# Masks in their own steps and wider tiles, shifts placed by transfers, and new engine orders in a decoder layer

## The diff under test

- The causal masks of ST leave the step X and become a step of their own (tm), placed earlier in the order. Masks use tiles of 64 by 64 in one pass, where they were tiles of 32 rows in two: 4 matmuls per mask set and not 8.
- From u = 2 on (6 of 8), the shifts are no longer added by two operations of VectorE. ScalarE copies the transposed maxima out (sh), and two transfers that it issues write 4 rows each into qT.
- x and ctx are loaded in eight transfers of half the size each; xT2 waits for xT0 and xT3 for xT1; the weights start after xT1, not after xT0.
- The maximum of the last sequence takes one reduction and one addition, with signed means from ScalarE; TensorE repeats 10 filling matmuls there and not 4. GpSimd writes the last rstd in two copies.
- In the feed-forward part, sq:1 stands ahead of mid and "total" ahead of "all" 2. All four orders are new.

```diff
-END_FILL, TAIL_FILL = 4, (6, 10)
+END_FILL, TAIL_FILL = 10, (6, 10)
...
 PE_ORDER = """
-q:0 ckv:0 keT q:1 k:0 k:1 veff SS:0:1 ckv:1 ckv:2 SS:2:3 k:2 wS:0 wS:1 V:0 M:0 SS:4:5 q:2 S:6 wS:2 k:3 X:7:0 V:1 X:8:1 M:1 X:9:2 wS:3 PV:0
-X:10:3 YT:0 wS:4 X:11:4 wS:5 PV:1 X:12:5 M:2 YT:1 X:13:6 PV:2 wS:6 X:14:7 YT:2 q:3 X:15:8 PV:3 q:4 X:16:9 YT:3 M:3 X:17:10 PV:4 wS:7 X:18:11
-V:2 YT:4 X:19:12 PV:5 X:20:13 M:4 YT:5 X:21:14 PV:6 V:3 X:22:15 YT:6 k:4 X:23:16 PV:7 ctxmax X:24:17 YT:7 M:5 X:25:18 PV:8 wS:8 X:26:19 YT:8
-wS:9 X:27:20 wS:10 PV:9 X:28:21 wS:11 YT:9 X:29:22 PV:10 M:6 X:30:23 YT:10 xoT X:31:24 PV:11 ST:25 YT:11 YY:26:27 M:7 PV:12 YY:28:29 YT:12
-PV:13 YY:30:31 YT:13 PV:14 PV:15 YT:14 YT:15 amax fp8 x2 ffn
+q:0 ckv:0 keT q:1 ckv:1 k:0 k:1 k:2 SS:0:1 ckv:2 veff SS:2:3 q:2 SS:4:5 M:0 wS:0 wS:1 wS:2 S:6 wS:3 q:3 tm:0 X:7:0 V:0 tm:1 X:8:1 tm:2 k:3
+X:9:2 tm:3 PV:0 M:1 X:10:3 YT:0 V:1 tm:4 X:11:4 wS:4 PV:1 tm:5 X:12:5 tm:6 M:2 YT:1 X:13:6 PV:2 wS:5 tm:7 X:14:7 YT:2 tm:8 V:2 X:15:8 tm:9
+wS:6 PV:3 X:16:9 tm:10 YT:3 M:3 X:17:10 PV:4 wS:7 tm:11 X:18:11 YT:4 tm:12 k:4 X:19:12 PV:5 q:4 tm:13 X:20:13 tm:14 YT:5 M:4 X:21:14 PV:6
+ctxmax tm:15 X:22:15 YT:6 tm:16 wS:8 X:23:16 PV:7 tm:17 X:24:17 M:5 YT:7 tm:18 X:25:18 tm:19 PV:8 X:26:19 V:3 YT:8 tm:20 X:27:20 tm:21 PV:9
+X:28:21 tm:22 M:6 YT:9 X:29:22 PV:10 tm:23 wS:9 X:30:23 YT:10 tm:24 wS:10 X:31:24 PV:11 ST:25 YY:26:27 YT:11 PV:12 M:7 PV:13 YT:12 YT:13
+YY:28:29 wS:11 YY:30:31 PV:14 PV:15 YT:14 YT:15 xoT amax fp8 x2 ffn
...
@@ ACT_ORDER, DVE_ORDER and POOL_ORDER, new strings alone @@
 ACT_ORDER = """
+q:0 ckv:0 keT q:1 ckv:1 k:2 ckv:2 veff wA:0 wA:1 wA:2 q:2 wA:3 wS:0 wS:1 wS:2 wS:3 q:3 ex:0 V:0 ex:1 k:3 wA:4 yT:0 ex:2 ex:3 V:1 wA:5 wS:4
+ex:4 yT:1 ex:5 sh:2 wA:6 ex:6 yT:2 wS:5 ex:7 V:2 ex:8 wS:6 yT:3 wA:7 ex:9 sh:3 ex:10 yT:4 wS:7 ex:11 wA:8 k:4 dist:0 yT:5 ex:12 q:4 ex:13
+sh:4 ex:14 yT:6 ex:15 cq1 wS:8 ex:16 yT:7 ex:17 sh:5 ex:18 yT:8 wA:9 ex:19 V:3 dist:1 ex:20 yT:9 ex:21 wA:10 sh:6 ex:22 yT:10 wS:9 ex:23
+wS:10 ex:24 yT:11 ex:25 ex:26 ex:27 sh:7 yT:12 yT:13 wA:11 dist:2 ex:28 wS:11 ex:29 ex:30 ex:31 yT:14 yT:15 xoT amax fp8 wF parts ffn
 """
 DVE_ORDER = """
+k:0 k:1 mx:0 mx:1 mx:2 mx:3 na:0 mx:4 ns:0 mx:5 mx:6 wL:0 wT:0 mx:7 wL:1 wT:1 na:1 mx:8 mx:9 ns:1 mx:10 wO:0 rd:0 yn:0 wU:0 mx:11 wO:1 na:2
+mx:12 rd:1 yn:1 mx:13 wU:1 wD:0 mx:14 wL:2 wO:2 rd:2 yn:2 mx:15 na:3 wT:2 mx:16 rd:3 yn:3 wD:1 mx:17 sta:0 mx:18 rd:4 yn:4 cmax:0 cmax:1
+mx:19 na:4 cmax:2 wU:2 far:0 mx:20 rd:5 yn:5 cmax:3 mx:21 ctxmax mx:22 wL:3 rd:6 yn:6 mx:23 na:5 wD:2 mx:24 cq1 rd:7 yn:7 mx:25 sta:1 mx:26
+rd:8 cq2 yn:8 mx:27 na:6 wT:3 mx:28 rd:9 yn:9 cq3 mx:29 wO:3 far:1 mx:30 wU:3 rd:10 yn:10 mx:31 na:7 wD:3 wL:4 wT:4 rd:11 yn:11 wO:4 wU:4
+wD:4 sta:2 rd:12 yn:12 rd:13 yn:13 own far:2 gs:0 gs:1 wL:5 wO:5 wT:5 wU:5 wD:5 rd:14 yn:14 rg:14 rd:15 yn:15 rg:15 gs:2 gs:3 sta:3 amax fp8
+ln2 x2 parts ffn
 """
 POOL_ORDER = """
+res:0 wC:0 res:1 rs:0 own wC:1 res:2 wC:2 res:3 rs:1 cq2 res:4 res:5 rs:2 res:6 xoT wC:3 rs:3 wC:4 wC:5 ln2 ffn
 """
 
 
...
-        return [("ST", st[2]), ("S", st[1])]
+        return [("S", st[1])]
+    if kind == "tm":
+        return [("ST", st[1])]
...
-        ident_h = sb("ident_h", [P, 2, P // ROWT, HALF], BF16)
-        mask_h = sb("mask_h", [P, 2, P // ROWT, HALF], BF16)
-        maskT_h = sb("maskT_h", [P, 2, P // ROWT, SEG - 2, HALF], BF16)
+        ident_h = sb("ident_h", [P, 2, HALF], BF16)
+        mask_h = sb("mask_h", [P, 2, HALF], BF16)
+        maskT_h = sb("maskT_h", [P, 2, SEG - 2, HALF], BF16)
...
+        def shifts_read(u):
+            return (shift_done, 2 * (u + 1)) if u < PLACED else (shift_copied, u + 1 - PLACED)
+        def shifts_in_place(u):
+            return (shift_done, 2 * (u + 1)) if u < PLACED else (shift_landed[u % 2], 32 * ((u - PLACED) // 2 + 1))
...
-            for b in range(1, B):
+            sp.dma_start(xT[:, :, tok(1)], xT_in[1]).then_inc(ld["xT1"], 16)
+            for b in range(2, B):
+                sp.wait_ge(ld[f"xT{b - 2}"], 16)
                 sp.dma_start(xT[:, :, tok(b)], xT_in[b]).then_inc(ld[f"xT{b}"], 16)
             sp.wait_ge(ld["xT3"], 16)
-            for b in range(B):
-                sp.dma_start(x_sb[:, QB * b:QB * (b + 1)], x[b].rearrange("(q p) c -> p q c", p=P)).then_inc(ld["x"], 16)
-                sp.wait_ge(ld["x"], 16 * (b + 1))
-            for n in range(B):
-                sp.dma_start(ctx_sb[:, n], ctx_in[n].rearrange("(k p) n -> p k n", p=P)).then_inc(ld["ctx"], 16)
-                sp.wait_ge(ld["ctx"], 16 * (n + 1))
             sp.dma_start(bias_sb[:], bias.to_broadcast([P, C])).then_inc(ld["bias"], 16)
             sp.dma_start(half_sb[:], half_in).then_inc(ld["half"], 16)
+            for n in range(NT):
+                b, q = divmod(n, QB)
+                sp.dma_start(x_sb[:, n], x[b, q * P:(q + 1) * P, :]).then_inc(ld["x"], 16)
+                sp.wait_ge(ld["x"], 16 * (n + 1))
+            for n in range(NT):
+                b, q = divmod(n, QB)
+                sp.dma_start(ctx_sb[:, b, q], ctx_in[b, q * P:(q + 1) * P, :]).then_inc(ld["ctx"], 16)
+                sp.wait_ge(ld["ctx"], 16 * (n + 1))
...
-            pool.wait_ge(ld["xT0"], 16)
+            pool.wait_ge(ld["xT1"], 16)
...
+                elif kind == "sh":
+                    u = st[1]
+                    b, c = divmod(u, CC)
+                    if u >= PLACED + 2:
+                        act.wait_ge(*shifts_in_place(u - 2))
+                    act.wait_ge(evac["q"], 2 * (piece_of(b, c) + 1))
+                    k = when_full(act, ("M", u))
+                    nc.scalar.activation(shift_rowsT[:, u % 2], bank(k)[:, 0:T], ACT.Copy).then_inc(shift_copied, 1)
+                    act.wait_ge(shift_copied, u + 1 - PLACED)
+                    for slot in range(2):
+                        rows = slice(HS * slot, P, ROWT)
+                        act.dma_start(qT[rows, b, slot, c, :], shift_rowsT[rows, u % 2]).then_inc(shift_landed[u % 2], 16)
...
+                    act.wait_ge(mv_done, NT)
+                    for n, sign in enumerate((-1.0, 1.0)):
+                        nc.scalar.activation(signed_mean[:, n], meanvar[:, NT - QB:NT, 0], ACT.Copy, scale=sign).then_inc(signed_done, 1)
...
-                        for n, op in enumerate((ALU.max, ALU.min)):
-                            nc.vector.tensor_reduce(ends[:, n], last_ends[:, n], AX_X, op).then_inc(ends_done, 1)
-                        dve.wait_ge(ends_done, 2)
-                        nc.vector.tensor_tensor(above[:], ends[:, 0], mean, ALU.subtract).then_inc(away_done, 1)
-                        nc.vector.tensor_tensor(below[:], mean, ends[:, 1], ALU.subtract).then_inc(away_done, 1)
-                        dve.wait_ge(away_done, 2)
-                        nc.vector.tensor_tensor(away[:, rows], above[:], below[:], ALU.max).then_inc(farthest_done[b], 1)
+                        nc.vector.tensor_reduce(ends[:], last_ends[:], AX_X, ALU.max).then_inc(ends_done, 1)
+                        for done in farthest_done[:-1]:
+                            dve.wait_ge(done, 1)
+                        dve.wait_ge(signed_done, 2)
+                        dve.wait_ge(ends_done, 1)
+                        nc.vector.tensor_tensor(away[:, NT - QB:].rearrange("p (s t) -> p s t", s=2), ends[:], signed_mean[:], ALU.add).then_inc(farthest_done[b], 1)
...
-                _, _, _, tiles = pair_of(p)
                 k = USES[("S", p)]["bank"]
-                for h in range(2):
-                    for e, j in enumerate(tiles):
-                        for half in range(2):
-                            rows, to = tile(j, half)
-                            first = P + HALF * half
-                            nc.tensor.matmul(bank(k + e)[to, first:first + P], ident_h[rows, h, j], mask_h[rows, h, j].rearrange("p (o t) -> p o t", o=1).to_broadcast([ROWT, 2, HALF]),
-                                             start=(h == 0), stop=False, skip_group_check=True)
+                for e in range(2):
+                    rows = slice(HALF * e, HALF * (e + 1))
+                    for half in range(2):
+                        first = P + HALF * half
+                        nc.tensor.matmul(bank(k + e)[HALF * half:HALF * (half + 1), first:first + P], ident_h[rows, e],
+                                         mask_h[rows, e].rearrange("p (o t) -> p o t", o=1).to_broadcast([HALF, 2, HALF]),
+                                         start=True, stop=False, skip_group_check=True)
...
-                pe.wait_ge(shift_done, 2 * (CC * b + c + 1))
+                pe.wait_ge(*shifts_in_place(CC * b + c))
...
+                        if kind == "X" and what == "ST":
+                            continue
...
+                elif kind == "tm":
+                    take(pe, ("ST", st[1]))
+                    pe.wait_ge(mask_done, 5)
+                    score_masks_T(st[1])
```

More of the change, by code:

```diff
@@ L63 @@
 FIRST_K = 2
+PLACED = 2
 NP_ = B * PAIRS
@@ L109 @@
[L109 to L112, removed]
@@ L176 @@
```

(83 more changed lines are left out.)

12 lines of the change are left out of this document (2 added, 10 removed).

## The computation

```python
# latent attention, causal
k_eff = (Wq.T @ Wuk).reshape(nh, hs, nl);  v_eff = (Wuv.T @ Wo.T) per head
c_kv  = x @ Wdkv.T;  q = x @ Wq.T
attn  = softmax(where(causal, (q @ k_eff) @ c_kv.T / sqrt(hs), -inf))
x = layernorm(x + (attn @ c_kv) @ v_eff)              # summed over the heads
# fp8 quantise with one scale over the whole x (and the whole ctx), then matmul
x = layernorm(x + dq(fp8(x)) @ dq(fp8(ctx)) + bias)
# ternary weights: per group of 64, scale = mean|w|, q = clip(round(w/scale), -1, 1)
h = silu(x @ Wg.T) * (x @ Wu.T);  hn = h * rsqrt(mean(h*h) + eps)
x = layernorm(x + hn @ Wp.T)
```

## Where the time went without the edit

| | before |
|---|---|
| time, median of 3 (us) | 129.12 (128.97 to 130.02) |
| the profiled execution, time (us) | 129.22 |
| its span on the slowest core, 4 (us) | 127.4 |
| spans of the 8 cores (us) | 123.1 to 127.4 |
| PE busy (us, share) | 102.6, 81% |
| DVE busy | 91.0, 71% |
| ACT busy | 67.8, 53% |
| POOL busy | 34.3, 27% |
| mean granted clock, core 4 | 0.956 |

### Its profile

One profiled execution on the slowest core, in us unless ns is written; L12 is line 12 of the kernel. 1 busy time (PEld: TensorE's weight loads), 2 busy tenths in 40 slices (PEclk: granted clock), 3 DMA queues, 4 the chain that ended last, 5 costly groups with the idle time before them and its releaser, 6 DMA issues.

```text
span 127.4 us, 5013 instructions; the slowest of 8 cores (123.1 to 127.4 us)
## 1 busy us (share of the span) xinstructions
PE 102.6 (81%) x2115; PEld 69.7 (55%) x2124; DVE 91.0 (71%) x243; ACT 67.8 (53%) x124; POOL 34.3 (27%) x60
## 2 busy tenths in 40 slices
PE   5999997997439889989699877899896609979940
PEld 1365665775326767767477565666563203379620
DVE  3603666697435698999999977999999977534441
ACT  3133646488434775965657849877768504014300
POOL 8940101101100220256922024014635040100311
PEclk9999999999995999999999999999999955899998
DMA  3996763675572426422001300000003104000001
GB/s 90 202 294 134 113 126 49 134 123 86 125 140 86 118 16 113 82 50 43 0 8 34 53 5 5 0 5 8 0 5 63 27 0 82 0 0 5 0 0 41
DMA packets 5878, 7.86 MB, mean 62 GB/s; under 512 B 608, under 2 KB 3936, under 8 KB 5856
## 3 DMA queue, kind: packets, MB, share of 16 engines
q0 software_dynamic: 1728, 3.15, 17.2%
q1 hardware_dynamic: 3696, 3.41, 9.4%
q10 hardware_dynamic: 432, 0.98, 2.9%
HBM read 7.41 MB, written 0.13 MB: 59 GB/s over the span
## 4 chain that ended last, share of the span: by engine, by line
PE 44%; DVE 32%; issue 10%; DMA 8%; POOL 3%; POOLq 0%; ACT 0%; DVEq 0%
PE psum L1050 9%; DVE neg_seg L792 8%; DMA w_sb<-w_delta 8%; PE psum L1203 4%; PE psum L1004 4%; PE psum L1104 3%; PE psum L1020 3%; PE psum L1096 3%; PE psum L1154 3%; PE psum L1112 2%; PE psum L1254 2%; PE psum L1087 2%; DVE stats L708 2%; DVE y_sb L827 2%; PE psum L1032 2%
## 5 line engine op out<-in xcount | busy, mean ns | idle before, releaser
L631 ACT ACTIVATE probs<-psum 128x768 f32<-128x768 f32 x32 | 25.5, 811 | 17.6 <-PE psum L1050 17.6
L792 DVE TENSOR_REDUCE neg_seg<-psum 128x10 f32<-128x640 f32 x32 | 26.1, 821 | 11.9 <-PE psum L1050 11.6
L1050 PE MATMUL psum<-kT,qT 32*64 32x256 f32 (+3 forms) x512 | 24.0, 311 | 4.0 <-issue 4.0
L1050 PE MATMUL psum<-qT,kT 32*64 32x192 f32 (+3 forms) x512 | 22.6, 307 | 0.3 <-DVE qT L815 0.3
L1050 PEld LDWEIGHTS psum<-kT,qT 32*64 32x64 f32 x512 | 19.4, 133 | 4.8 <-issue 4.3
L1050 PEld LDWEIGHTS psum<-qT,kT 32*64 32x64 f32 x512 | 18.3, 133 | 0.5 <-DVE qT L815 0.5
L1154 PE MATMUL psum<-probs,v_aug 128*32 128x256 f32 (+1 forms) x256 | 14.2, 340 | 1.2 <-ACT probs L631 0.7
L1020 PE MATMUL psum<-mask_h,ident_h 32*64 32x128 bf16 x256 | 9.0, 229 | 5.3 <-DVE neg_seg L792 5.2
L1004 PE MATMUL psum<-group_b 128*128 128x512 bf16 x32 | 11.7, 529 | 2.0 <-DVE group_b L737 1.5
L1032 PE MATMUL psum<-maskT_h,ident_h 32*64 32x192 bf16 x256 | 10.9, 255 | 0.6 <-issue 0.6
L1020 PEld LDWEIGHTS psum<-mask_h,ident_h 32*64 32x64 bf16 x256 | 4.3, 104 | 11.9 <-DVE neg_seg L792 9.9
(11 more groups left out here) (151 smaller groups left out, 187.1 us busy)
## 6 DMA issues: line engine op xcount, KB each, us to landing
w_sb<-in_w_ffn POOLq DMA_DIRECT2D x6, 256.0 KB, 5.1
w_sb<-w_delta POOLq DMA_DIRECT2D x6, 256.0 KB, 3.9
xT<-in_xT SPq DMA_DIRECT2D x4, 256.0 KB, 8.3
x_sb<-in_x SPq DMA_DIRECT2D x4, 256.0 KB, 4.7
ctx_sb<-in_ctx SPq DMA_DIRECT2D x4, 256.0 KB, 3.0
w_first<-in_w_first ACTq DMA_DIRECT2D x1, 320.0 KB, 3.6
w_second<-in_w_second ACTq DMA_DIRECT2D x1, 320.0 KB, 6.2
w_third<-in_w_third ACTq DMA_DIRECT2D x1, 320.0 KB, 8.7
```

Of the source, the lines that this page charges most:

```text
L631: nc.scalar.activation(probs[:, t % PTN].rearrange("p (e s) -> p e s", e=2), bank(k, 2).rearrange("p (e s) -> p e s", e=2)[:, :, 0:KEYS], ...
L792: nc.vector.tensor_reduce(neg_seg[:, CC * b + c, slot, tiles[0]:tiles[-1] + 1], bank(k, 2).rearrange("p (e s t) -> p e s t", e=2, t=HALF)[ ...
L1050: ins = nc.tensor.matmul(bank(k + e)[to, first:first + c1 - c0], stationary[rows, b, slot, c, r0:r1], moving[rows, b, slot, c, c0:c1], sta ...
```

## Measured

New time over old: 1.0433, so slower.

| | before | after |
|---|---|---|
| median (us) | 129.85 (10 runs) | 135.28 (133.8 to 136.31, 8 runs) |
| ratio after to before | | 1.0433, 95% interval 1.0375 to 1.0491 |
| profiled span, slowest core (us) | 127.4, core 4 | 133.2, core 3 |
| spans of the 8 cores (us) | 123.1 to 127.4 | 125.2 to 133.2 |

The change made the kernel 4.3% slower; 124.4 us was forecast. Ratios leave disturbed runs out and medians don't, so a ratio can differ from the quotient of two medians.

A forecast was written before the change was run, and what follows sets the result against it. VectorE was taken to set the pace from 50 to 95 us. From 129.1 us, 4.0 (shifts), 0.7 (tail) and 0.5 (stall) came off and 0.5 (last shifts through ScalarE and a transfer) went on: 124.4 us, range 121.5 to 128.0.

The forecast's parts named there:

- Could vanish with smaller transfers: A 3.31 us stall in which the engine waited for nothing the profile shows might go; 0.5 us counted as gain.
- VectorE relieved of shifts, 4 us: Mostly in the full stage: 12 shift additions of 474 ns leave VectorE, 5.7 us, of which 4 us counted as gain.
- The feared wait for the transfers of the shifts: In the attention steps: shift transfers land late and each group of ST waits 1 us or more; part of the rival.
- VectorE sets the pace: From 50 to 95 us VectorE was taken as the limit, busy for 9.21 to 9.81 of every 10 us.
- TensorE's step shorter by 0.2 us, through fewer mask matmuls: In each of some 25 steps; needed for VectorE's relief to show, not added to it.
- The tail, 0.7 us gained: Two operations fewer before the maximum and a clock held up around a 0.81 us matmul; 0.7 us gain.
- the rival that I named: Late shift transfers and weight work behind the last maxima eat the relief: about 130.5 us; chance of slower 0.07.
- later chunks of weights: Named among the costs, as chunks of weights that come later; given no size of its own.
- some 3 us for twelve of them and six copies: ScalarE's added work, six copies and the issue of 12 small transfers: perhaps 3 us, for which it has room.

## Afterwards

### Why the prediction was wrong

The forecast was 124.4 us, 5 us faster; the kernel took 135.3 us, 4.3% slower. The main cause: x and ctx were loaded in 16 transfers of 128 KB, each issued only when the one before had landed. Each needed about 2 us or more to land in spite of its small size (medians of 3.0 us for x and 2.2 for ctx on the slowest core), so ctx was complete only at 56 to 62 us. VectorE, which follows a strict order, asked for it at 51 to 55 us in the middle of the attention, and stood idle for 5.1 to 9.4 us on seven of eight cores. With nothing but the wait between the ctx transfers taken away, the changed kernel took 128.3 us and not 135.3, and its ratio to the kernel before went from 1.043 to 0.988. That is 7.0 of the 10.9 us between forecast and measurement; the other 3.9 us lie in the steps on VectorE's pace, the tail and the early stage.

- **"Could vanish with smaller transfers"**, said of a stall of 3.3 us in which TensorE waited for nothing that the profile shows (0.5 us counted as a gain, and nothing as a cost). This was the step that failed. I took the transfers as a possible relief and never asked when ctx lands and when it is first needed, though the trace of before had both: its last transfer was issued at 42.2 us and had landed at 44.9, and the first maximum of ctx ran at 52.7 (core 4). That left 7.8 us of slack, and 4.3 to 7.9 on the eight cores. Eight more landings in the chain, four for x and four for ctx, used up more than that. The small transfers put alone into the kernel before made it 140.5 us. The slack was small also because the first maximum of ctx waits for all of it, in both kernels, though it reads only the first of four sequences; no run changed that.
- **The cost didn't end with the wait.** The stretch from the 17th to the 25th row maximum took 8 us longer than with large transfers (26.46 and 18.54 us, medians of the cores), of which the wait is about 7. Behind the idle time the granted clock was 0.66 over ten us on the slowest core, with 0.50 in places.
- **The stall itself** was nearly gone (at most 1.1 us per core, where it was 1.2 to 4.4), but not by smaller transfers: it was as short with large ones in the changed kernel (at most 1.1 us), and 1.0 to 3.2 us with small ones alone in the kernel before. Which part of the change removed it is open.
- **VectorE relieved of shifts, 4 us.** About right for this term alone: the kernel with large transfers took 133.2 us with all shifts back on VectorE and 129.6 us with them placed by transfers, 2.5% by the ratios, or some 3.2 us. But only about 1.3 us of it showed between the 17th and the 32nd row maximum, in the full stage that the prediction meant, and 1.4 us behind the last one. The feared wait for the transfers of the shifts was at most 0.4 us.
- **"VectorE sets the pace", busy for 9.21 to 9.81 of every 10 us from 50 to 95 us.** Only half right. The stage between the rows that it read is looser, in the kernel before:

```profile
70.00:80.00 10.00, 8.09 (x249) 5.95 (x243) 8.25 (x26) 7.50 (x14) 2.14 (x3) 1.00 0.12 23
```

  (TensorE 8.09, VectorE 8.25.) With the late ctx gone and the relief in place, the kernel was still no faster than before (129.6 us, ratio 1.000). From the 25th to the 32nd row maximum the steps gained only 0.4 us (15.89 to 15.49), and from the 17th to the 25th they lost 0.5 (18.09 to 18.54), with TensorE busy for 18.0 us of it and VectorE for 16.4: VectorE now waits for TensorE. From 60 to 90 us, the kernel with large transfers and with ScalarE making the parts of x2 early has these sums:

```profile
60.00:90.00 30.00, 28.04 (x687) 18.61 (x686) 25.70 (x64) 21.50 (x38) 9.16 (x12) 1.00 0.12 21
```

  TensorE is busy for 28.0 of 30 us, where it was 26.1 before, and VectorE for 25.7, where it was 27.8. Both were near their limit, and a relief of one ran into the other.
- **TensorE's step shorter by 0.2 us, through fewer mask matmuls.** It was some 0.14 us: in the 17th to 25th step a mask set of the scores fell from 0.30 to 0.24 us and one of the transposed scores from 0.36 to 0.28. Against that the new order put eight matmuls of a projection, 2.0 us, into the same stretch, so that TensorE had more to do there and not less (18.0 us, and 16.9 before).
- **The tail, 0.7 us gained.** Wrong in sign up to x2. From the last row maximum to the last division of the attention it took 15.1 us and not 13.7; the new order of VectorE has eleven operations on weights in this stretch where the old one had five, which is the likely reason, though no run undid that alone. This fits one half of the rival that I named (130.5 us), work on weights as the end of the attention. From there to the rstd of the last sequence it took 2.30 us and not 1.78, of which 0.3 is GpSimd's, whose two copies take 1.04 us where one took 0.72. The granted clock was higher with the ten filling matmuls, as meant (from the last division to x2 a median of 0.93, where it was 0.68), but the stretch from that rstd to the one of the core's own rows got only 0.3 us shorter (7.22 to 6.91). The parts of x2, the input of the feed-forward part, then waited for the last weights, 2.25 us behind that rstd and not 1.54. With ScalarE making the parts first the kernel went from 129.6 to 128.6 us, with overlapping intervals. The prediction named later chunks of weights and gave them no price.
- **The early stage** I left out. ScalarE now waits for the second chunk of weights with the copy of a projection behind it (up to 4.8 us), where the kernel before had no such wait over 0.2 us. From the first to the eighth row maximum kernels with the same program up to there took 11.3 to 14.7 us (medians of the cores), and 11.9 before. With the copy put first the time was 127.5 and not 128.6 us, a difference that isn't settled.

The Trainium skill's page "DMA: Bandwidth & Descriptors", section "Anatomy of one DMA — SWDGE (gpsimd) path", gives a transfer a fixed cost of about 2.0 us, mostly the confirmation that the last byte landed, plus bytes by 436 GB/s. By that an estimate for 128 KB is 2.3 us and for 256 KB 2.6 us. The transfers here were issued by SyncE and not GpSimd. The trace agrees for the small ones of ctx, with a median of 2.2 us; the large ones of ctx took 3.0 us, and those of x, beside other transfers, 3.0 us for 128 KB and 4.7 us for 256 KB. The same page's section "Rules for kernel authors" says to issue a transfer early and wait for it late; the kernel without the wait between the transfers of ctx shows it with 128.3 against 135.3 us.

What stays open: which part of the change made the stretch from the eighth to the 17th row maximum 5 us shorter (26.3 to 21.2 us). It wasn't the relief of VectorE, since it took 20.9 us with all shifts back there; no run undid the masks, the orders of the engines or the loads of xT alone. In the kernel with large transfers the losses in the early stage and the tail used that gain up.

### What to carry to other kernels

For each transfer that a change splits or chains, put down from the trace when its last byte lands and when its first reader comes up in that engine's order; the slack between the two is the budget, and each landing in a chain costs its full latency. Where pacing isn't needed for correctness, let the transfers overlap and wait once, at the reader, for the full count of all of them. Before counting the relief of the busiest engine as time, look at the second busiest in the same stage, and at every part of it: at 9.8 and 9.0 of ten us there is less than 1 us per ten to be had.

### What the runs showed of the hardware

- Halving a load of ctx from 256 to 128 KB shortened its landing from 3.0 to 2.2 us only on the slowest cores, and from 3.3 to 2.1 over all eight (medians); eight in flight took 3.0 us each (median of all cores) and were all issued within 3.7 to 5.1 us.
- A mask matmul of a 64 by 64 tile took 237 ns where one of a 32 by 64 tile took 229; half as many of them took 7.4 us of TensorE and not 9.0.
- A transfer of 4 KB issued by ScalarE holds its queue for 0.5 us; the prediction had counted some 3 us for twelve of them and six copies. From the kernel with large transfers and early parts of x2:

```profile
L652 ACTq DMA_DIRECT2D qT<-shift_rowsT x12: 501/510/1063, 43.3 to 90.8; - x12
L647 ACT ACTIVATE shift_rowsT<-psum x6: 366/378/384, 42.9 to 89.9; 128x256 f32<-128x256 f32 x6
```

  (minimum, median and maximum in ns.) Twelve at 510 ns and six copies at 378 ns are 8.4 us of ScalarE, which was busy for 21.5 of the 30 us from 60 to 90.
- In the slowest core of the kernel after, TensorE was busy for 1.98 of the 5 us from 59 to 64 us, in which its granted clock fell, and the clock was 0.50 (1.2 GHz) from 64 to 68 us, though it was busy again for 3.72 of these 4 us:

```profile
59.00:64.00 5.00, 1.98 (x44) 1.34 (x44) 4.76 (x10) 1.51 (x3) 0.00 (x0) 0.87 0.30 52
64.00:68.00 4.00, 3.72 (x56) 2.35 (x57) 2.20 (x6) 1.20 (x2) 0.71 (x1) 0.50 0.03 6
```
